# Streamed operands at multiples of 256 bytes, and a place within 256 bytes for each slot of the two weight rings

### What is the reference?

```python
def reference(x, itok_B_0_15, itok_B_2_6, ...):
    x = x + attn(cond(x, weights, itok_B_0_15), qkv_w, out_w, gate_w, norm_w)
    return x + ffn(cond2(x, W_gate, W_up, W_down, A_*, B_*, itok_B_2_6), weight_real, bias)
# cond:  einsum('bct,bcd->bdt', x, weights[condition])
# attn:  qkv = silu(h @ qkv_w.T), 32 heads of 128, decayed linear attention in blocks of 32,
#        RMS norm, sigmoid(h @ gate_w.T) * normed @ out_w.T
# cond2: gate, up = x @ W.T + B (A x) * 0.5 with A, B picked by batch; down(silu(gate) * up) likewise
# ffn:   x @ (mean|W| * sign(W)).T + bias, W 512 x 512
```

### What was edited?

The two rings become one flat tensor each, in which every slot begins at a place of its own within 64 floats (256 bytes), relative to the start of that tensor; the places are in `HI_AT` and `LO_AT`. A ring grows from 6,144 floats to 6,376 (`w_hi`) and 6,304 (`w_lo`). The unused tensor `gap` grows from 32 to 64 floats a partition, so that everything allocated behind it lies elsewhere within 256 bytes. No instruction is added, removed or moved, and no shape, order or wait is another.

```diff
+LINE = 64
+HI_AT, LO_AT = [48, 16, 48, 16, 0, 40], [8, 40, 40, 8, 56, 32]
...
+def ring_size(places):
+    at = 0
+    for place in places:
+        at += (place - at) % LINE + UNIT
+    return at
...
+        def placed(name, places):
+
+            at, slots, whole = 0, [], sb(name, [P, ring_size(places)], F32R)
+            for place in places:
+                at += (place - at) % LINE
+                slots.append(whole[:, at:at + UNIT])
+                at += UNIT
+            return slots
...
-        w_hi = sb("w_hi", [P, RING, UNIT], F32R)
-        w_lo = sb("w_lo", [P, RING, UNIT], F32R)
+        w_hi = placed("w_hi", HI_AT)
+        w_lo = placed("w_lo", LO_AT)
...
-        sb("gap", [P, KH * B])
+        sb("gap", [P, 64])
...
-                    mm = three(pe, dst[:, col(j, TOK)], w_hi[:, slot, at], w_lo[:, slot, at], t_hi[:, k, :],
+                    mm = three(pe, dst[:, col(j, TOK)], w_hi[slot][:, at], w_lo[slot][:, at], t_hi[:, k, :],
                                t_lo[:, k, :], k == 0, k == KH - 1)
...
```

More of the change, by code:

```diff
@@ L288, in unit_parts @@
             load, c0, width, pair = UNITS[u]
-            return raw[:, load % RAWS, c0:c0 + width], w_hi[:, u % RING, 0:width], w_lo[:, u % RING, 0:width]
+            return raw[:, load % RAWS, c0:c0 + width], w_hi[u % RING][:, 0:width], w_lo[u % RING][:, 0:width]
         def last_use(u):
@@ L412, in first_values @@
                         pe.wait_ge(t_hi_done, t + 1)
-                        pe.matmul(dst[t][:, :], t_hi[:, k, col(t)], w_hi[:, 0, col(k, BANK)], start=k == 0, stop=False)
+                        pe.matmul(dst[t][:, :], t_hi[:, k, col(t)], w_hi[0][:, col(k, BANK)], start=k == 0, stop=False)
                     for t in range(TILES):
                         pe.wait_ge(t_lo_done, t + 1)
-                        pe.matmul(dst[t][:, :], t_lo[:, k, col(t)], w_hi[:, 0, col(k, BANK)], start=False, stop=False)
+                        pe.matmul(dst[t][:, :], t_lo[:, k, col(t)], w_hi[0][:, col(k, BANK)], start=False, stop=False)
                 for k in range(2):
@@ L419, in first_values @@
                     for t in range(TILES):
-                        pe.matmul(dst[t][:, :], t_hi[:, k, col(t)], w_lo[:, 0, col(k, BANK)], start=False, stop=False)
+                        pe.matmul(dst[t][:, :], t_hi[:, k, col(t)], w_lo[0][:, col(k, BANK)], start=False, stop=False)
                 pe.wait_ge(hi_done, 1)
@@ L424, in first_values @@
                         for k in range(2, KH):
-                            pe.matmul(dst[t][:, :], left[:, k, col(t)], w_hi[:, 1, col(k - 2, BANK)],
+                            pe.matmul(dst[t][:, :], left[:, k, col(t)], w_hi[1][:, col(k - 2, BANK)],
                                       start=False, stop=False)
@@ L429, in first_values @@
                     for k in range(2, KH):
-                        mm = pe.matmul(dst[t][:, :], t_hi[:, k, col(t)], w_lo[:, 1, col(k - 2, BANK)],
+                        mm = pe.matmul(dst[t][:, :], t_hi[:, k, col(t)], w_lo[1][:, col(k - 2, BANK)],
                                        start=False, stop=k == KH - 1)
@@ L443, in values @@
                             at, n = col(k, BANK), 2 * a + k
-                            mm = three(pe, dst[:, :], t_hi[:, n, col(t)], t_lo[:, n, col(t)], w_hi[:, slot, at],
-                                       w_lo[:, slot, at], n == 0, n == KH - 1)
+                            mm = three(pe, dst[:, :], t_hi[:, n, col(t)], t_lo[:, n, col(t)], w_hi[slot][:, at],
+                                       w_lo[slot][:, at], n == 0, n == KH - 1)
                     mm.then_inc(proj_done, 1)
@@ L494, in project_out @@
                     at = slice(i * HID + n * P, i * HID + (n + 1) * P)
-                    mm = three(pe, piece_at(bank_acc, n), w_hi[:, slot, at], w_lo[:, slot, at],
+                    mm = three(pe, piece_at(bank_acc, n), w_hi[slot][:, at], w_lo[slot][:, at],
                                go_hi[:, pair % 2, col(i, TOK)], go_lo[:, pair % 2, col(i, TOK)],
@@ L515, in gate_up_piece @@
                     at = col(KH * j + k)
-                    mm = three(pe, bank_gu(f)[:, col(j, TOK)], w_hi[:, slot, at], w_lo[:, slot, at], hx_hi[:, k, :],
+                    mm = three(pe, bank_gu(f)[:, col(j, TOK)], w_hi[slot][:, at], w_lo[slot][:, at], hx_hi[:, k, :],
                                hx_lo[:, k, :], j + k == 0, False, True)
@@ L529, in first_chunk @@
                     pieces = [(bank[:, col(j, TOK)], hi, lo, j + k == 0, k == KH - 1 and bank is bank_s)
-                              for bank, his, los in [(bank_gu(0), w_hi[:, slot, :], w_lo[:, slot, :]),
+                              for bank, his, los in [(bank_gu(0), w_hi[slot][:, :], w_lo[slot][:, :]),
                                                      (bank_s, a_hi[:, :, :, :].rearrange("p m b r -> p (m b r)"),
@@ L582, in down @@
                 for n in range(2 * half, 2 * half + 2):
-                    mm = three(pe, bank_y[n][:, 0:TOK], w_hi[:, slot, col(n)], w_lo[:, slot, col(n)],
+                    mm = three(pe, bank_y[n][:, 0:TOK], w_hi[slot][:, col(n)], w_lo[slot][:, col(n)],
                                fa_hi[:, f % 3, :], fa_lo[:, f % 3, :], f == 0, False)
@@ L750, in _ @@
             for k in range(2):
-                act.activation(w_hi[:, 0, col(k, HID)], raw[:, 0, col(k, HID)], ACT.Copy).then_inc(first_hi, 1)
+                act.activation(w_hi[0][:, col(k, HID)], raw[:, 0, col(k, HID)], ACT.Copy).then_inc(first_hi, 1)
             for step, units in att_plan:
@@ L899, in _ @@
                 dve.wait_ge(first_hi, k + 1)
-                dve.tensor_tensor(w_lo[:, 0, at], raw[:, 0, at], w_hi[:, 0, at].bitcast(F32), ALU.subtract
+                dve.tensor_tensor(w_lo[0][:, at], raw[:, 0, at], w_hi[0][:, at].bitcast(F32), ALU.subtract
                                   ).then_inc(first_lo, 1)
```

### Where does the old version spend its time?

One profiled execution on the slowest core, in us unless ns is written; L12 is line 12 of the kernel. 1 busy time (PEld: TensorE's weight loads), 2 busy tenths in 40 slices (PEclk: granted clock), 3 DMA queues, 4 the chain that ended last, 5 costly groups with the idle time before them and its releaser, 6 DMA issues.

```text
span 330.3 us, 8698 instructions; the slowest of 8 cores (327.3 to 330.3 us)
## 1 busy us (share of the span) xinstructions
PE 322.5 (98%) x3373; PEld 309.0 (94%) x3373; DVE 185.0 (56%) x253; ACT 183.2 (55%) x280; POOL 31.4 (9%) x32
## 2 busy tenths in 40 slices
PE   8899999999999999999999999999999899999996
PEld 7799899989997999999899989999999799999996
DVE  2557566774546754746454574457446846554434
ACT  1567488464637853764577375537555445755221
POOL 0001010068002001100300030003003000000000
PEclk9999999999999999999999999999999999999999
DMA  6998996547882746567345558571441024552001
GB/s 166 309 329 271 276 337 203 230 148 215 267 288 94 259 138 248 184 218 242 144 152 193 201 193 261 184 256 41 152 154 41 1 64 153 176 186 95 2 1 66
DMA packets 10648, 58.94 MB, mean 178 GB/s; under 512 B 1520, under 2 KB 3184, under 8 KB 5104
## 3 DMA queue, kind: packets, MB, share of 16 engines
q1 hardware_dynamic: 9504, 53.08, 48.3%
q0 software_dynamic: 816, 5.05, 4.8%
q10 hardware_dynamic: 288, 0.26, 0.2%
HBM read 57.86 MB, written 0.52 MB: 177 GB/s over the span
## 4 chain that ended last, share of the span: by engine, by line
PE 95%; DVE 2%; issue 1%; ACT 1%; POOL 0%; DVEq 0%; ACTq 0%; POOLq 0%
PE bank L306 29%; PE bank L308 28%; PE bank L307 28%; PE bank L482 3%; PE bank L466 2%; PE bank L616 1%; PE bank L384 1%; PE bank L537 1%; PE bank L395 1%; PE bank L602 1%; PE bank L541 1%; PE bank L538 1%; PE bank L425 1%; DVE res L979 1%; DVE rstd L916 1%
## 5 line engine op out<-in xcount | busy, mean ns | idle before, releaser
L815 DVE TENSOR_TENSOR w_lo<-side_raw,w_hi 128x1024 fp32r<-128x1024 f32 (+1 forms) x85 | 95.8, 1152 | 42.8 <-ACT w_hi L680 42.6
L306 PE MATMUL bank<-t_hi,w_hi 128*128 128x256 f32 x384 | 108.0, 281 | 0.0
L307 PE MATMUL bank<-t_lo,w_hi 128*128 128x256 f32 x384 | 107.8, 281 | 0.0
L308 PE MATMUL bank<-t_hi,w_lo 128*128 128x256 f32 x384 | 107.8, 281 | 0.0
L680 ACT ACTIVATE w_hi<-side_raw 128x1024 fp32r<-128x1024 f32 (+1 forms) x85 | 82.0, 994 | 3.8 <-DMA side_raw<-ffn_w_dram 2.0
L306 PEld LDWEIGHTS bank<-t_hi,w_hi 128*128 128x128 f32 x384 | 72.3, 188 | 0.5 <-issue 0.2
L307 PEld LDWEIGHTS bank<-t_lo,w_hi 128*128 128x128 f32 x384 | 72.4, 188 | 0.3
L308 PEld LDWEIGHTS bank<-t_hi,w_lo 128*128 128x128 f32 x384 | 72.3, 188 | 0.0
L306 PE MATMUL bank<-go_hi,w_hi 128*128 128x256 f32 x128 | 36.9, 288 | 0.0
L308 PE MATMUL bank<-go_hi,w_lo 128*128 128x256 f32 x128 | 36.1, 282 | 0.4 <-issue 0.4
L819 DVE SCALAR_TENSOR_TENSOR w_lo<-side_raw,norm_sb,w_hi 128x512 fp32r<-128x512 f32 x32 | 22.6, 748 | 24.1 <-ACT w_hi L686 21.6
(11 more groups left out here) (147 smaller groups left out, 507.2 us busy)
## 6 DMA issues: line engine op xcount, KB each, us to landing
side_raw<-weights_dram SPq DMA_DIRECT2D x40, 1024.0 KB, 5.9
side_raw<-ffn_w_dram SPq DMA_DIRECT2D x11, 768.0 KB, 4.3
mask_sb<-masks_dram SPq DMA_DIRECT2D x8, 128.0 KB, 9.1
side_raw<-lin_n_dram POOLq DMA_DIRECT2D x1, 1024.0 KB, 5.9
side_raw<-lin_t_dram POOLq DMA_DIRECT2D x1, 1024.0 KB, 5.7
side_raw<-x_tok_dram SPq DMA_DIRECT2D x1, 512.0 KB, 6.2
xt<-x_t_dram SPq DMA_DIRECT2D x1, 512.0 KB, 7.7
out_dram<-res SPq DMA_DIRECT2D x2, 128.0 KB, 1.8
```

Of the source, the lines that this page charges most:

```text
L306: pe.matmul(dst, l_h, r_h, start=first, stop=False, skip_group_check=shared)
L307: pe.matmul(dst, l_h, r_l, start=False, stop=False, skip_group_check=shared)
L308: return pe.matmul(dst, l_l, r_h, start=False, stop=last, skip_group_check=shared)
L815: dve.tensor_tensor(lo, src, hi.bitcast(F32), ALU.subtract).then_inc(lo_done, 1)
```

### How long did it take before?

| | before |
|---|---|
| time, median of 3 runs | 331.83 us (331.82 to 331.86) |
| profiled execution: its time | 331.86 us |
| profiled execution: span of the slowest core | 330.3 us (cores 327.3 to 330.3) |
| granted TensorE clock, all cores | 1.000 |
| PE busy / weight loads busy | 322.5 us (98%) / 309.0 us (94%) |
| DVE busy / ACT busy | 185.0 us (56%) / 183.2 us (55%) |
| DMA moved | 58.94 MB, 178 GB/s |

### Did it help?

Faster: a run takes 1.3% less time than it did.

| | before | after |
|---|---|---|
| time, median | 331.82 us (331.36 to 331.86) | 327.09 us (326.19 to 328.55) |
| ratio, after to before | | 0.9866, 95% interval 0.9836 to 0.9895 |
| profiled execution: its time / span of the slowest core | 331.86 / 330.3 us | 327.44 / 325.8 us |
| PE busy / weight loads busy | 322.5 / 309.0 us | 316.6 / 303.7 us |
| DVE busy / ACT busy | 185.0 / 183.2 us | 185.1 / 183.3 us |

The kernel became 1.3% faster. The two other engines do the same work in the same time; only TensorE's went down.

What follows compares the result with a forecast made beforehand. The prediction took TensorE, with 95% of the chain of waits, to bound the kernel. From 331.82 us it took off 2.5 us (1.2 ns at each of 2,050) and added nothing, giving 329.3 us, between 323.5 and 332.3.

Steps and rivals of the forecast that it cites:

- TensorE bounds the kernel and only the distance of its matmuls in time can move: Whole kernel: TensorE holds 95% of the chain of waits; time moves only if its matmuls follow at another distance.
- The matmuls cost what their starts say: 118.3 ns each for 256 columns, 233.8 for 512: TensorE's starts before the change, 100.69 to 107.50 us: one matmul of 256 columns every 118.3 ns, of 512 every 233.8.
- 1.2 ns at each of 2,050 matmuls, 2.5 us: Estimated gain on TensorE's path: 1.2 ns less at each of 2,050, together 2.5 us less, with nothing added.
- Between 323.5 and 332.3 us: Range given for the whole kernel's time, around the predicted 329.3 us.
- A chance of 0.16 for slower by over 0.2%: Whole kernel: chance of slower by over 0.2%, beside 0.56 for faster by over 0.2% and 0.28 for within 0.2%.

### Why was the prediction nearly right, and where its reasoning failed?

The cause of the gain: the next matmul's weights are loaded while the present one streams its columns (in the trace a weight load of 0.19 us starts together with the matmul of 0.28 us ahead of it), and the pace of the matmuls moved, from 113.8 to 119.9 ns over the placements, with the distance between the two, the start of the weights minus the start of the streamed columns, modulo 256 bytes. The change made this distance 64 or 192 bytes for four of the six ring slots, where it had been 32. In these, matmuls of 256 columns came every 113.9 to 115.8 ns in place of 118.3, 4.4 us over the kernel; the time went from 331.82 to 327.09 us. It is the distance that does it, not the alignment in the change's description: with streams and weights all moved by 96 bytes, so that no stream was aligned, the kernel took 327.25 us; with the streams aligned and the slots left in place it took 332.8 us.

- **TensorE bounds the kernel and only the distance of its matmuls in time can move.** Right. Gaps, the other engines' busy time and the plain float32 matmuls are the same within 0.3 us.
- **The matmuls cost what their starts say: 118.3 ns each for 256 columns, 233.8 for 512.** Right as a reading, and it does not hang on the transfers: before, the pace was 118.2 ns both from 40 to 50 us, with the DMA engines 97% busy, and from 300 to 310 us, with 7%. With the same instructions, order and granted clock, the addresses of the weights against the stream moved it: to 113.8 ns with all high weights 64 and all low weights 192 bytes from the stream, and to 119.9 ns with weights and streams both at multiples of 256 bytes.
- **1.2 ns at each of 2,050 matmuls, 2.5 us.** The term of the sum that was mis-sized. No run shows 1.2 ns: it was the author's estimate. Measured in its place were 2.3 ns (118.3 to 116.0 over all matmuls of 256 columns with ring weights), and 2.2 ns for a matmul of 512 columns, which the sum put at nothing. The gain of 4.7 us is nearly twice the estimate. Nor was the change all that could be had: 4.5 ns on average (118.3 to 113.8, with one place for the high and one for the low weights), and 5.0 in a step that ran fast throughout (113.3). (The count was a little low; the kernel's loops give 2,099 matmuls of 256 columns, 1,932 of them with ring weights, and 192 of 512.)
- **Between 323.5 and 332.3 us.** The direction held and the 327.09 us lie within the range, in part by luck: the 1.2 ns had no row behind it, and the gain stayed at 2.3 ns only because two of the six slots gained nothing and two others only in part of their steps.
- **A chance of 0.16 for slower by over 0.2%.** It did not come about: the slots at 0, 32, 128 and 160 bytes from the stream came out at 118.3 on average, as before, 0.06 us in all. But slower placements exist: all slots 128 bytes from the streams took 119.0 ns and 332.8 us.
- **What the rows before say of placement.** The prediction names none of them for its 1.2 ns, and some gave a hint. In the kernel before the 1,932 matmuls with ring weights have them 32 bytes from the stream, and 167 others (weights in `a`, `b`, `ad`, `bd`, `sgn`) have weights and streams both at 96, distance 0. In the table of lines (count, busy us, mean ns) most of those are 1 to 4 ns longer than the 281 of the ring's, with `a_hi` as an exception:

```profile
L306 PE MATMUL bank<-t_hi,w_hi 128*128 128x256 f32 x384 | 108.0, 281 | 0.0
...
L307 PE MATMUL bank<-rk_lo,b_hi 128*128 128x256 f32 x22 | 6.3, 285 | 0.0
...
L537 PE MATMUL bank<-hx_hi,a_hi 128*128 128x256 f32 x8 | 2.1, 280 | 0.0
...
L607 PE MATMUL bank<-y_hi,sgn 128*128 128x256 f32 x8 | 2.0, 283 | 0.0
```

From start to start those with `b_hi`, `ad_hi` and `sgn` came every 119.4 to 120.0 ns against 118.3 (`a_hi` 118.3). That small difference between like shapes was a sign that addresses matter, and that equal places may be the bad case.

That the distance decides is thus shown, by moving everything together and by setting all slots to one distance. That it decides alone is not. With the slots spread as in the change and the streams left at 96, the slot at 192 and 64 bytes ran at 117 to 120 ns, where the same distances modulo 256 ran at 113.3 in the changed kernel. And one placement can run at two paces: with all weights 64 bytes from the stream, whole steps ran at 113.3 ns and others at 117.8 on one core, and the same step ran at 117.9 ns on one core and 113.3 on another, with the granted clock at 1.000 on both. Instructions and addresses are the same there, and on core 4 the slow pace was kept at 117.7 to 117.8 ns through six steps in a row; what sets it was not shown. Why the distance counts stays open too, and no run separates a period of 128, 256 or 512 bytes.

### What carries over to other kernels?

Where TensorE's matmuls follow one another with a new weight load each, measure the distance between starts in the trace and look at the addresses: group the intervals by (stationary minus streamed) modulo 256 and see whether groups of one shape differ. For float32r with 256 columns, try the weights 64 or 192 bytes from the stream. Here all high weights at 64 and all low ones at 192 were the fastest (323.37 us), and of the placements tried everything on the same boundary was the slowest per matmul (119.9 ns). Look at the paces step by step, as a mean can mix two. A tensor laid between two others shifts every address behind it, so a change in an unrelated buffer can move the time by 1%: with the unused `gap` at 88 floats in place of 64 and nothing else different, the changed kernel took 331.37 us in place of 327.09. Compare placements before crediting anything else.

### What did the runs show of the hardware that was not expected?

- With instructions and clock the same, the place of the operands within 256 bytes moved the time from 332.8 to 323.4 us, by 2.8%.
- Two paces for one placement, with all weights 64 bytes from the stream: 113.3 and 117.9 ns in steps of the same core, each kept through neighbouring steps, and in the same step of two cores.
- The pace did not depend on whether VectorE or ScalarE was at work: before, the mean over the eight cores was 118.2 ns with both idle and 118.2 ns with both busy at the start of the matmul.
- Matmuls of 512 columns, with the ring streamed and the tokens stationary, have other good places: with distance 0 they came every 227.7 ns (before, at 32 bytes, 233.2; with the high weights at 64 and the low at 192, 230.3), though of the placements tried it is the worst for 256 columns (119.9).
